# Four reorderings around the opening of a mixture-of-experts stage: gelu, one-hot choices, tile copy, row numbers

## The chip, the core and the metric

The kernel runs on one NeuronCore of a Trainium2 chip. Its engines work side by side from queues of their own, each in the order in which its program is written, and wait for each other on semaphores: TensorE (PE, matrix products; PEld is its weight load), VectorE (DVE), ScalarE (ACT), GpSimd (POOL, which here also issues the indirect transfers) and SyncE (SP, which issues plain transfers). The metric is the device time of one execution in microseconds (us), as the median of several runs.

## The reference, cut to what matters

Four residual layers over 16 batches of 512 rows of 128 numbers, each behind a normalisation. The first three (a mixer, a feed-forward layer and an attention) run before the stretch that is changed. The last is the expert layer:

```python
x = layernorm(x)
scores = x @ expert_tokens.T                     # 8 experts
_, topk_idx = top_k(scores, 2)
for i in range(8):
    w = mean(topk_idx == i)                      # 0, 1/2
    h = gelu(x @ W1[i] + b1[i])                  # 128 -> 512
    h = gelu(h @ W2[i] + b2[i])                  # 512 -> 512
    outputs += (h @ W3[i] + b3[i]) * w           # 512 -> 128
x = x + outputs
```

All of it is in 32 bits.

## The kernel before

**Stages.** Mixer and feed-forward share one loop over the batches, attention and routing a second. Routing normalises the 4 x 128 rows of a batch, scores them, takes the best two experts of each row, counts how many earlier rows went to that expert and so gives each row two places in an internal table `dispatched`; POOL scatters the rows there, each with its row number in column 128. The expert stage then works through that table in tiles of 256 rows, expert by expert, some 67 tiles, the fullest expert first. The last three batches are routed while the first three tiles are already computed: this is the opening, written out by hand at the end of each engine's program, and it lies from about 440 to 505 us.

**One tile.** SP loads it into `xin`, a single buffer. PE transposes it (L1294), ACT copies it as `xh` (`copy_x`, L1014), DVE takes the rest `xl` (`split_x`, L1716). Each product of a layer is three matmuls, high by high, low by high and high by low: layer 1 at L1305 to L1307, layer 2 at L1313 to L1315, layer 3 at L1338 to L1340. ACT applies `gelu1` (L1021) and `gelu2` (L1027); DVE splits their results into a high and a low part (`split1`, `split2`, both at L1721 and L1723). `copy_y` (L1032) adds the bias, PE transposes back (L1346), DVE copies out (`copy_rows`, L1737), and POOL adds the 256 rows to the output in two indirect transfers (`add_rows`, L802). Tile 0 is computed alone; from then on layer 2 of tile g+1 and layer 3 of tile g are interleaved. In layer 2 of tiles 1 and 2 the fourth group of columns is held back: PE begins that layer only when all four `gelu2` of the tile before are done, and DVE begins the next `split1` only when the held group is done.

**Last batches.** `normalise_rows` on ACT (L967 and L960), transposes on PE (L1086), `copy_xT` on ACT (L866), scores (L1232), `best_scores` and `best_experts` on DVE, then `choices_one_hot` and `choices_of_both` (L1563, L1570), `ranks` on PE (L1240), `places`, `chosen_places` and `row_numbers` on DVE (L1576 to L1589), `scatter` on POOL (L747, eight transfers a batch). `make_table` on DVE turns the counts into the table of tiles.

**Row numbers.** They pass through three buffers of 256: `copy_ids` takes them out of `xin` (`ids_next`, L774), `shift_to_mid` (L779) and `shift_to_cur` (L785) hand them on. SP loads tile t once `copy_ids` of tile t-1 is done and tile t-1 is transposed; `copy_rows` waits for `shift_to_cur` of its tile, and that for the transfers of the tile before.

```python
def add_rows(g, ahead, between=None):
    if ahead == 2: copy_ids(g + 2)
    ...            # two indirect transfers, then between()
    if ahead == 2: shift_to_cur(g + 1); shift_to_mid(g + 2)
```

Between two calls of `add_rows` POOL also issues the weights of the expert after the next, 128 x 512 blocks from HBM (`load_weights`, L285 to L290): the third expert's five transfers behind the sixth tile of the first expert, the later ones in two portions inside `expert`.

Of the kernel before, what the change touches and what calls it, by code (L numbers as in the profile page):

```python
# [39 lines left out]
def build(nc, x_in, W1, b1, W2, b2, W3, b3, fw1, fb1, fw2, fb2, Wq, Wk, Wv, Wc, Ltri,  # L40
          expert_tokens, EW1, Eb1, EW2, Eb2, EW3, Eb3, out):
    B, L, D = x_in.shape
# [24 lines left out]
    with ExitStack() as ctx:  # L67
# [587 lines left out]
        def _(pool):  # L655
# [86 lines left out]
            def scatter(i, u, numbers):  # L742
                for m in numbers:
                    k, t = m // T, m % T
                    if m == 0:
                        wait_apart(pool, consts, (r_idx, i + 1))
                    pool.indirect_dma_start(  # L747
                        out=xdisp, out_offset=bass.IndirectOffsetOnAxis(ap=idx[u][:, k, t:t + 1], axis=0),
                        in_=xrow[u][:, t, :], in_offset=None).then_inc(r_scattered[u], 16)
# [20 lines left out]
            def copy_ids(g):  # L770

                moved = [] if isinstance(g, int) and g == 0 else [(m_mid, g)]
                wait_apart(pool, consts, (m_xin, 16 * (g + 1)), *moved)
                pool.tensor_copy(ids_next[:, :], xin[:, :, D].bitcast(I32)).then_inc(m_ids, 1)  # L774

            def shift_to_mid(g):
                taken = [] if isinstance(g, int) and g == 0 else [(m_cur, g)]
                wait_apart(pool, consts, (m_ids, g + 1), *taken)
                pool.tensor_copy(ids_mid[:, :], ids_next[:, :]).then_inc(m_mid, 1)  # L779
# [11 lines left out]

            def add_rows(g, ahead, between=None):

                if ahead == 2:
                    copy_ids(g + 2)
                if ahead == 1:
                    keep_last_ids(g + 1)

                ids_of, rows_of = (ids_last, yout_last) if ahead == 0 else (ids_cur, yout)
                wait_apart(pool, consts, (m_y, g + 1), (m_cur, g + 1))  # L800
                for s in range(S):
                    pool.indirect_dma_start(  # L802
                        out=out, out_offset=bass.IndirectOffsetOnAxis(ap=ids_of[:, s:s + 1], axis=0),
                        in_=rows_of[:, s, :], in_offset=None, compute_op=ALU.add).then_inc(m_added, 16)
                if between is not None:
                    between()
                if ahead == 2:
                    shift_to_cur(g + 1)
                    shift_to_mid(g + 2)
                if ahead == 0:  # L810
                    wait_apart(pool, consts, (m_added, 16 * S * (g + 1)))

            def expert(e, loads):
                n, first = count(pool, TILES_OF, e), count(pool, FIRST_OF, e)
                for t in range(SPLIT_TILES):
                    add_rows(first + t, 2)
                if loads:
                    pool.wait_ge(w_split, PIECES * (e + 2))
                    x = expert_at(pool, e + 2)
                    load_weights(pool, x, 0, w_loaded)  # L820
                add_rows(first + SPLIT_TILES, 2)
                if loads:
                    load_weights(pool, x, 1, w_loaded)
                    load_weights(pool, x, 2, w_loaded)
                with pool.Fori(SPLIT_TILES + 1, n) as t:
                    add_rows(first + t, 2)

            copy_ids(0)
            shift_to_mid(0)
# [6 lines left out]
            scatter(B - 3, 1, range(4, 8))  # L836
            scatter(B - 2, 0, range(0, 4))
            pool.wait_ge(x_stored, 16 * (B + 1))
            add_rows(0, 2, lambda: scatter(B - 2, 0, range(4, 8)))
            add_rows(1, 2, lambda: scatter(B - 1, 2, range(0, 4)))  # L840
            add_rows(2, 2, lambda: scatter(B - 1, 2, range(4, 8)))
            for t in range(3, FULL):
                add_rows(t, 2)
            pool.wait_ge(w_split, 2 * PIECES)
            third_expert = expert_at(pool, 2)
            for third in range(3):
                load_weights(pool, third_expert, third, w_loaded)
            pool.wait_ge(r_table, 1)
            with pool.Fori(FULL, count(pool, TILES_OF, 0)) as t:
                add_rows(t, 2)  # L850
            for e in range(1, NE - 2):
                expert(e, True)
            expert(NE - 2, False)
            n, first = count(pool, TILES_OF, NE - 1), count(pool, FIRST_OF, NE - 1)
            with pool.Fori(0, n - 2) as t:
                add_rows(first + t, 2)
            before_last, final = count(pool, BEFORE_LAST_OF, NE - 1), count(pool, LAST_OF, NE - 1)
            add_rows(before_last, 1)
            add_rows(final, 0)
# [3 lines left out]
        def _(act):  # L863
            def copy_xT(v, n):
                act.wait_ge(xT_done[v], n + 1)
                act.activation(xnT[v][:, :], xT_ps[v][:, :], ACT.Copy).then_inc(xT_copied[v], 1)  # L866
# [97 lines left out]
            def normalise_rows(step, r, u):  # L964
                if u < 2:
                    wait_apart(act, consts, (r_scattered[u], 8 * SCATTERS * (r - u)))
                act.activation(xrow[u][:, :, D].bitcast(I32), ids[:, rows(r * T, T)], ACT.Copy)  # L967
                normalise(step, 1, B + r, x_of(r), xrow[u])
# [43 lines left out]
            def copy_x(g):  # L1012
                act.wait_ge(m_xT, g + 1)
                act.activation(xh[:, :], ex_of(g), ACT.Copy).then_inc(m_xh, 1)  # L1014

            def gelu1(g, p, cs):
                for c in cs:
                    act.wait_ge(m_l1, EC * g + c + 1)
                    if not (isinstance(g, int) and g == 0):
                        act.wait_ge(m_s1, EC * g + c - EC + 1)  # L1020
                    act.activation(g1f[:, c, :], l1_ps[c % 2][:, :], ACT.Gelu, bias=ebias[p][:, c:c + 1])\  # L1021
                        .then_inc(m_g1, 1)

            def gelu2(g, p):
                for c in range(EC):
                    act.wait_ge(m_l2, EC * g + c + 1)
                    act.activation(g2f[:, c, :], l2_of(g, c), ACT.Gelu, bias=ebias[p][:, EC + c:EC + c + 1])\  # L1027
                        .then_inc(m_g2, 1)
# [32 lines left out]
            copy_x(1)  # L1061
            copy_xT(1, 2 * B - 2)
            gelu1(1, 0, (0, 1))
            normalise_rows(B + 2, B - 1, 2)
            gelu2(0, 0)
            gelu1(1, 0, (2, 3))
            copy_xT(1, 2 * B - 1)
            copy_y(0, 0)
            copy_x(2)
            gelu1(2, 0, (0, 1))  # L1070
            for h in range(1, FULL - 2 - SPLIT_TILES):
                tile(h, 0, 0, 0, None, None)
# [336 lines left out]
        def _(dve):  # L1409
# [315 lines left out]
            def split1(g, cs):  # L1725
                if 0 in cs and held_back(g - 1):
                    dve.wait_ge(m_l2, EC * g)
                split_hidden(g, cs, m_g1, g1f, g1h, g1l, m_h1, m_s1)

            def split2(g):  # L1730
                split_hidden(g, range(EC), m_g2, g2f, g2h, g2l, m_h2, m_s2)
# [97 lines left out]
            best_scores(B - 1)  # L1829
            copy_rows(0)  # L1830
            best_experts(B - 1)
            split1(2, (0, 1))
            choices_one_hot(B - 1)
            choices_of_both(B - 1, 1)
            split2(1)
            places(B - 1)
            chosen_places(B - 1)
# [40 lines left out]
```

## Time and profile before

| | us |
|---|---|
| median of 3 runs | 1083.99 (1082.79 to 1084.38) |
| the profiled execution | 1080.74 |
| its span, first to last instruction | 1078.9 |
| PE busy in the span | 1037.3 |
| DVE busy | 850.8 |
| ACT busy | 558.2 |
| POOL busy | 566.3 |

The profiled execution took 1.84 us beside its span, and 3.25 us less than the median of the timed runs. A saving read from the trace is taken off its own time first and off the median then. In the rows below, a timeline row begins with the start in us and the duration; a bracket at its end is how long the engine stood idle before it and who released it. The end of a matmul is modelled, so two starts tell more than an end.

### The profile page before, as it was taken

What the parts mean: (1) busy time and instruction counts of PE and PEld (TensorE: products, weight loads), DVE (VectorE), ACT (ScalarE), POOL (GpSimd) and SP (SyncE); (2) the same over time, 40 slices, a digit from 0 to 9 for tenths busy, and PEclk for the clock granted to TensorE, in tenths of its full rate; (3) what the DMA queues carried; (4) which work ended last, traced back from release to release, by engine and by line L of the source; (5) the groups of instructions that cost most, each with busy time, mean ns of one, the idle gap of its engine ahead of it and who ended that gap; (6) DMA issues with size and microseconds to landing.
All of it is one profiled execution on the core that took longest, in us unless ns stands there. A gap on an engine that the chain in (4) does not pass through costs nothing.

```text
span 1078.9 us, 25586 instructions
## 1 busy us (share of the span) xinstructions
PE 1037.3 (96%) x7495; PEld 901.1 (84%) x7495; DVE 850.8 (79%) x2758; ACT 558.2 (52%) x1271; POOL 566.3 (52%) x633
## 2 busy tenths in 40 slices
PE   5999999999999999889999999999999999999995
PEld 4677776566666666789999999999999999999994
DVE  7999994999999999867676676776776776776663
ACT  4888885455455454544354454544544544544442
POOL 5333333448888888755544445445445444444443
PEclk9999999999999999899999999999999999999998
DMA  5100000011111113233432324224333323322221
GB/s 159 43 1 0 0 0 1 10 33 40 56 53 40 55 51 100 74 100 78 89 51 51 79 46 89 46 41 94 51 50 74 52 50 75 52 30 31 31 30 15
DMA packets 76434, 54.43 MB, mean 50 GB/s; under 512 B 7924, under 2 KB 70600, under 8 KB 76360
## 3 DMA queue, kind: packets, MB, share of 16 engines
q0 software_dynamic: 26176, 26.89, 14.9%
q1 hardware_dynamic: 50184, 26.66, 9.0%
q8 instruction: 34, 0.56, 0.2%
q14 instruction: 40, 0.33, 0.1%
HBM read 26.90 MB, written 26.62 MB: 50 GB/s over the span
## 4 chain that ended last, share of the span: by engine, by line
PE 81%; DVE 8%; issue 3%; ACT 3%; POOL 2%; DMA 1%; DVEq 0%; POOLq 0%; SPq 0%; ACTq 0%
PE ps L1313 11%; PE ps L1315 11%; PE ps L1314 11%; PE ps L1225 9%; PE ps L1178 4%; PE ps L1129 4%; PE ps L1305 3%; PE ps L1338 3%; PE ps L1340 3%; PE ps L1339 3%; PE ps L1306 3%; PE ps L1307 3%; PE ps L1213 2%; PE ps L1142 2%; PE ps L1086 2%
## 5 line engine op out<-in xcount | busy, mean ns | idle before, releaser
L1313 PE MATMUL ps<-g1h,wh 128*128 128x256 f32 x1072 | 313.7, 293 | 2.5 <-ACT region L1027 2.0
L1315 PE MATMUL ps<-g1h,wl 128*128 128x256 f32 x1072 | 301.9, 282 | 0.0
L1314 PE MATMUL ps<-g1l,wh 128*128 128x256 f32 x1072 | 301.4, 281 | 0.0
L802 POOL DMA_INDIRECT out_dram<-region,ids_cur x132 | 210.4, 1594 | 147.5 <-DVE region L1737 108.8
L1313 PEld LDWEIGHTS ps<-g1h,wh 128*128 128x128 f32 x1072 | 201.7, 188 | 3.8 <-issue 2.1
L1314 PEld LDWEIGHTS ps<-g1l,wh 128*128 128x128 f32 x1072 | 202.3, 189 | 0.0
L1315 PEld LDWEIGHTS ps<-g1h,wl 128*128 128x128 f32 x1072 | 201.7, 188 | 0.0
L1032 ACT ACTIVATE region<-ps,ebias 128x256 f32<-128x256 f32 x67 | 31.9, 475 | 241.3 <-PE ps L1340 241.3
L747 POOL DMA_INDIRECT dispatched<-xrow,idx x128 | 130.2, 1017 | 49.5 <-issue 31.5
L1021 ACT ACTIVATE region<-ps,ebias 128x256 f32<-128x256 f32 x268 | 113.0, 475 | 68.3 <-PE ps L1307 68.0
L1225 PE MATMUL ps<-region,tri 128*128 128x512 f32 x256 | 122.0, 599 | 2.0 <-DVE region L1531 1.5
L1723 DVE TENSOR_TENSOR g2l<-region,g2h 128x256 fp32r<-128x256 f32 x268 | 115.4, 431 | 9.2
L1723 DVE TENSOR_TENSOR g1l<-region,g1h 128x256 fp32r<-128x256 f32 x268 | 114.0, 425 | 9.3
L1027 ACT ACTIVATE region<-ps,ebias 128x256 f32<-128x256 f32 x268 | 105.2, 474 | 14.6 <-PE ps L1315 13.9
L537 POOL TENSOR_TENSOR region<-region 128x1024 f32<-128x1024 f32 x48 | 93.0, 1955 | 36.9 <-ACT region L931 36.1
L1721 DVE CAST g2h<-region 128x256 fp32r<-128x256 f32 x268 | 82.6, 308 | 15.1 <-ACT region L1027 13.7
L1531 DVE TENSOR_TENSOR region<-ps,region 128x512 f32<-128x512 f32 x128 | 85.7, 682 | 7.0 <-PE ps L1225 6.9
L1716 DVE TENSOR_TENSOR xl<-ps,xh 128x256 fp32r<-128x256 f32 x67 | 28.5, 425 | 68.7 <-ACT xh L1014 68.5
L1721 DVE CAST g1h<-region 128x256 fp32r<-128x256 f32 x268 | 76.9, 287 | 5.2 <-PE ps L1315 3.4
L1737 DVE COPY region<-ps 128x256 f32<-128x256 f32 x67 | 28.4, 425 | 65.1 <-PE ps L1346 63.7
L449 POOL TENSOR_TENSOR rstd<-veps,neghalf 128x4 f32<-128x4 f32 x33 | 35.9, 1089 | 80.6 <-DVE veps L440 80.6
L1305 PE MATMUL ps<-xh,wh 128*128 128x256 f32 x268 | 77.2, 288 | 0.7 <-DVE xl L1716 0.7
(215 smaller groups left out, 2316.5 us busy)
## 6 DMA issues: line engine op xcount, KB each, us to landing
region<-dispatched SPq DMA_DIRECT2D x67, 132.0 KB
wraw<-in_L_ffn_W_dram POOLq DMA_DIRECT2D x24, 256.0 KB
dispatched<-padrow SPq DMA_DIRECT2D x36, 132.0 KB
xres<-in_L_attn_x_dram SPq DMA_DIRECT2D x16, 256.0 KB, 2.9
out_dram<-xres SPq DMA_DIRECT2D x16, 256.0 KB, 2.4
wraw<-in_L_ffn_W_dram POOLq DMA_DIRECT2D x6, 512.0 KB, 4.4
out_dram<-region,ids_cur POOLq DMA_INDIRECT x132
dispatched<-xrow,idx POOLq DMA_INDIRECT x128, 2.3
```

The lines of the kernel that those rows point to most:

```text
L537: return engine.tensor_tensor(kv[KV_OF[t]].rearrange("p (h e d) -> p h e d", e=HD, d=HD), k4.to_broadcast([P, NH, HD, HD]), v4.to_broadcas ...
L747: pool.indirect_dma_start(out=xdisp, out_offset=bass.IndirectOffsetOnAxis(ap=idx[u][:, k, t:t + 1], axis=0), in_=xrow[u][:, t, :], in_offs ...
L802: pool.indirect_dma_start(out=out, out_offset=bass.IndirectOffsetOnAxis(ap=ids_of[:, s:s + 1], axis=0), in_=rows_of[:, s, :], in_offset=No ...
L1021: act.activation(g1f[:, c, :], l1_ps[c % 2][:, :], ACT.Gelu, bias=ebias[p][:, c:c + 1])\
L1027: act.activation(g2f[:, c, :], l2_of(g, c), ACT.Gelu, bias=ebias[p][:, EC + c:EC + c + 1])\
L1225: pe.matmul(cum_ps[half][:, :], tri[:, :], kv[KV_OF[t]][:, half * HALF:half * HALF + HALF], start=True, stop=True).then_inc(k_cum, 1)
L1305: pe.matmul(bank, wh[p][:, cols], xh[:, :], start=True, stop=False)
L1313: pe.matmul(bank, wh[p][:, at2:at2 + P], g1h[:, k, :], start=(k == 0), stop=False)
L1314: pe.matmul(bank, wh[p][:, at2:at2 + P], g1l[:, k, :], start=False, stop=False)
L1315: last = pe.matmul(bank, wl[p][:, at2:at2 + P], g1h[:, k, :], start=False, stop=(k == EC - 1))
L1721: dve.tensor_copy(gh[:, c, :], gf[:, c, :]).then_inc(hi, 1)
L1723: dve.tensor_tensor(gl[:, c, :], gf[:, c, :], gh[:, c, :].bitcast(F32), ALU.subtract).then_inc(lo, 1)
```

## The change

Four edits, no instruction's work changed:

- ACT: the four `gelu2` of tile 0 stand ahead of normalising the last batch; `copy_xT` of that batch stands behind `copy_y` of tile 0 and `copy_x` of tile 2.
- DVE: the one-hot choices of the last batch stand ahead of the first `split1` of tile 2.
- POOL: `copy_ids` moves from the start of `add_rows(g + 1)` to the end of `add_rows(g)`; tile 2's is written out ahead of the first call, and the loop of the last expert is one turn shorter with that turn written out.

```diff
             def add_rows(g, ahead, between=None):
-                if ahead == 2:
-                    copy_ids(g + 2)
                 if ahead == 1:
                     keep_last_ids(g + 1)
...
-                if ahead == 2:
+                if ahead >= 2:
                     shift_to_cur(g + 1)
                     shift_to_mid(g + 2)
+                if ahead == 3:
+                    copy_ids(g + 3)
...
+            copy_ids(2)
-            add_rows(0, 2, lambda: scatter(B - 2, 0, range(4, 8)))
+            add_rows(0, 3, lambda: scatter(B - 2, 0, range(4, 8)))
...
-            with pool.Fori(0, n - 2) as t:
-                add_rows(first + t, 2)
+            with pool.Fori(0, n - 3) as t:
+                add_rows(first + t, 3)
+            add_rows(count(pool, BEFORE_LAST_OF, NE - 1) - 1, 2)
...
             gelu1(1, 0, (0, 1))
+            gelu2(0, 0)
             normalise_rows(B + 2, B - 1, 2)
-            gelu2(0, 0)
             gelu1(1, 0, (2, 3))
-            copy_xT(1, 2 * B - 1)
             copy_y(0, 0)
             copy_x(2)
+            copy_xT(1, 2 * B - 1)
             gelu1(2, 0, (0, 1))
...
             best_experts(B - 1)
-            split1(2, (0, 1))
             choices_one_hot(B - 1)
             choices_of_both(B - 1, 1)
+            split1(2, (0, 1))
             split2(1)
```

ACT in the opening, before, from the first two `gelu1` of tile 1 to those of tile 2:

```order
L1021 ACTIVATE region<-ps,ebias 128x256 x2
L967 ACTIVATE xrow<-ids 128x4
L960 ACTIVATE xrow<-xres,shift,rstd 128x128 x4
L1027 ACTIVATE region<-ps,ebias 128x256 x4
L1021 ACTIVATE region<-ps,ebias 128x256 x2
L866 ACTIVATE xnT<-ps 128x512
L1032 ACTIVATE region<-ps,ebias 128x256
L1014 ACTIVATE xh<-ps 128x256
L1021 ACTIVATE region<-ps,ebias 128x256 x2
```

The same stretch of ACT now (line numbers are two higher):

```order
L1023 ACTIVATE region<-ps,ebias 128x256 x2
L1029 ACTIVATE region<-ps,ebias 128x256 x4
L969 ACTIVATE xrow<-ids 128x4
L962 ACTIVATE xrow<-xres,shift,rstd 128x128 x4
L1023 ACTIVATE region<-ps,ebias 128x256 x2
L1034 ACTIVATE region<-ps,ebias 128x256
L1016 ACTIVATE xh<-ps 128x256
L868 ACTIVATE xnT<-ps 128x512
L1023 ACTIVATE region<-ps,ebias 128x256 x2
```

The four `gelu2` passed the normalising (two rows of it), and the copy of the batch's transpose fell behind two steps of the tiles.

DVE at the last batch's choices, before, from `copy_rows` of tile 0 to the first split of `gelu2`:

```order
L1737 COPY region<-ps 128x256
L1558 MAX_INDEX ps<-top,ps 128x8 x4
L1721 CAST g1h<-region 128x256
L1723 TENSOR_TENSOR g1l<-region,g1h 128x256
L1721 CAST g1h<-region 128x256
L1723 TENSOR_TENSOR g1l<-region,g1h 128x256
L1563 TENSOR_TENSOR onehot<-ps,iota 128x64
L1570 TENSOR_REDUCE chosen<-onehot 128x32
L1721 CAST g2h<-region 128x256
```

The same stretch of DVE now:

```order
L1739 COPY region<-ps 128x256
L1560 MAX_INDEX ps<-top,ps 128x8 x4
L1565 TENSOR_TENSOR onehot<-ps,iota 128x64
L1572 TENSOR_REDUCE chosen<-onehot 128x32
L1723 CAST g1h<-region 128x256
L1725 TENSOR_TENSOR g1l<-region,g1h 128x256
L1723 CAST g1h<-region 128x256
L1725 TENSOR_TENSOR g1l<-region,g1h 128x256
L1723 CAST g2h<-region 128x256
```

The two rows of choices passed the four rows of the split.

POOL behind the sixth tile, before, from `shift_to_mid` over the third expert's weights to the loop:

```order
L779 COPY ids_mid<-ids_next 128x2
L506 TENSOR_LOAD order
...
L285 DMA wraw<-in_L1_ffn_W1_dram 128x512
...
L290 DMA wraw<-in_L1_ffn_W2_dram 128x512
L503 TENSOR_LOAD table
...
L849 ISA
L774 COPY ids_next<-region 128x2
```

The same place of POOL now:

```order
L779 COPY ids_mid<-ids_next 128x2
L774 COPY ids_next<-region 128x2
L506 TENSOR_LOAD order
...
L285 DMA wraw<-in_L1_ffn_W1_dram 128x512
...
L290 DMA wraw<-in_L1_ffn_W2_dram 128x512
L503 TENSOR_LOAD table
```

The copy of the row numbers passed two reads of tables and five transfers of weights.

## Rows read from the trace of the kernel before

**Rows 1.** The page: busy time of PE, its share and its instructions
```profile
PE 1037.3 (96%) x7495; PEld 901.1 (84%) x7495; DVE 850.8 (79%) x2758; ACT 558.2 (52%) x1271; POOL 566.3 (52%) x633
```

**Rows 2.** PE's waits, whole span: us in total, times, longest us
```profile
PE ps L1313 <- ACT region L1027: 2.0, 1, 2.0
...
PE ps L1294 <- DMA region<-dispatched: 1.5, 1, 1.5
PE ps L1240 <- DVE chosen L1570: 1.5, 1, 1.5
```

**Rows 3.** Timeline of PE, opening and sixth tile: start, duration
```profile
456.49 0.28 PE L1315 MATMUL ps<-g1h,wl 128*128 128x256 f32 x1
...
459.44 0.36 PE L1313 MATMUL ps<-g1h,wh 128*128 128x256 f32 x1 [1.97 <-ACT region L1027]
...
466.12 0.38 PE L1305 MATMUL ps<-xh,wh 128*128 128x256 f32 x1 [0.71 <-DVE xl L1716]
...
478.41 0.39 PE L1305 MATMUL ps<-xh,wh 128*128 128x256 f32 x1
...
537.04 0.44 PE L1294 MATMUL ps<-ident,region 128*128 128x128 f32 x2 [1.49 <-DMA region<-dispatched]
```

**Rows 4.** Timeline of ACT, opening
```profile
456.21 1.65 ACT L960 ACTIVATE xrow<-xres,shift,rstd 128x128 f32<-128x128 f32 x4 [1.15 <-issue]
457.77 1.53 ACT L1027 ACTIVATE region<-ps,ebias 128x256 f32<-128x256 f32 x4
...
464.38 0.60 ACT L866 ACTIVATE xnT<-ps 128x512 f32<-128x512 f32 x1 [4.35 <-PE ps L1086]
```

**Rows 5.** Timeline of DVE, opening
```profile
458.25 0.29 DVE L1721 CAST g2h<-region 128x256 fp32r<-128x256 f32 x1
...
462.20 0.20 DVE L1576 TENSOR_TENSOR ps<-ps,carry 128x32 f32<-128x32 f32 x1 [1.21 <-PE ps L1240]
...
462.90 0.28 DVE L1721 CAST g1h<-region 128x256 fp32r<-128x256 f32 x1
...
465.64 0.42 DVE L1716 TENSOR_TENSOR xl<-ps,xh 128x256 fp32r<-128x256 f32 x1 [1.33 <-ACT xh L1014]
...
470.80 0.36 DVE L1721 CAST g1h<-region 128x256 fp32r<-128x256 f32 x1 [1.52 <-PE ps L1315]
...
472.40 0.22 DVE L1563 TENSOR_TENSOR onehot<-ps,iota 128x64 f32<-128x64 uint32 x1
...
472.79 0.28 DVE L1721 CAST g2h<-region 128x256 fp32r<-128x256 f32 x1
...
477.93 0.42 DVE L1716 TENSOR_TENSOR xl<-ps,xh 128x256 fp32r<-128x256 f32 x1
...
482.26 0.29 DVE L1721 CAST g1h<-region 128x256 fp32r<-128x256 f32 x1 [1.89 <-PE ps L1315]
```

**Rows 6.** Timeline of POOL, opening and sixth tile
```profile
463.77 0.96 POOL L747 DMA_INDIRECT dispatched<-xrow,idx  x1 [4.81 <-DVE idx L1589]
466.97 0.97 POOL L747 DMA_INDIRECT dispatched<-xrow,idx  x1 [2.25 <-issue]
...
479.45 0.40 POOL L785 COPY ids_cur<-ids_mid 128x2 int32<-128x2 int32 x1
...
493.35 1.60 POOL L802 DMA_INDIRECT out_dram<-region,ids_cur  x1 [2.52 <-DVE region L1737]
...
527.15 0.18 POOL L779 COPY ids_mid<-ids_next 128x2 int32<-128x2 int32 x1 [0.15 <-POOL ids_cur L785]
...
531.98 0.26 POOL L774 COPY ids_next<-region 128x2 int32<-128x2 int32 x1
```

**Rows 7.** The chain of waits, 455 to 545 us: start, duration, what
```profile
532.46 4.54 DMA region<-dispatched
```

**Rows 8.** The tile `dispatched`: durations in ns, min/median/max
```profile
L747 POOL DMA_INDIRECT dispatched<-xrow,idx x128: 954/962/1437, 235.2 to 501.1; - x128
```

**Rows 9.** Windows: stretch, length, busy of PE, PEld, DVE, ACT, POOL, PEclk, DMA, GB/s
```profile
444.00:448.00 4.00, 3.73 (x16) 3.45 (x17) 3.04 (x10) 1.03 (x3) 3.10 (x3) 0.50 0.20 51
```

More of the change, by code:

```diff
@@ L820, in expert @@
                     load_weights(pool, x, 0, w_loaded)
-                add_rows(first + SPLIT_TILES, 2)
+                add_rows(first + SPLIT_TILES, 3)
                 if loads:
@@ L825, in expert @@
                 with pool.Fori(SPLIT_TILES + 1, n) as t:
-                    add_rows(first + t, 2)
+                    add_rows(first + t, 3)
             copy_ids(0)
@@ L838, in _ @@
             pool.wait_ge(x_stored, 16 * (B + 1))
-            add_rows(0, 2, lambda: scatter(B - 2, 0, range(4, 8)))
-            add_rows(1, 2, lambda: scatter(B - 1, 2, range(0, 4)))
-            add_rows(2, 2, lambda: scatter(B - 1, 2, range(4, 8)))
+            copy_ids(2)
+            add_rows(0, 3, lambda: scatter(B - 2, 0, range(4, 8)))
+            add_rows(1, 3, lambda: scatter(B - 1, 2, range(0, 4)))
+            add_rows(2, 3, lambda: scatter(B - 1, 2, range(4, 8)))
             for t in range(3, FULL):
-                add_rows(t, 2)
+                add_rows(t, 3)
             pool.wait_ge(w_split, 2 * PIECES)
@@ L849, in _ @@
             with pool.Fori(FULL, count(pool, TILES_OF, 0)) as t:
-                add_rows(t, 2)
+                add_rows(t, 3)
             for e in range(1, NE - 2):
@@ L854, in _ @@
             n, first = count(pool, TILES_OF, NE - 1), count(pool, FIRST_OF, NE - 1)
-            with pool.Fori(0, n - 2) as t:
-                add_rows(first + t, 2)
+            with pool.Fori(0, n - 3) as t:
+                add_rows(first + t, 3)
+            add_rows(count(pool, BEFORE_LAST_OF, NE - 1) - 1, 2)
             before_last, final = count(pool, BEFORE_LAST_OF, NE - 1), count(pool, LAST_OF, NE - 1)
```

## The prediction, made before the changed kernel ran

> **What bounds the kernel now.** I read the busy line of the page first, then PE's waits, then the timelines of the four engines at each wait that the change can touch. PE is busy 96% of the span [rows 1], so time can only be won where PE stands still or where its clock is down. The waits view names three stalls that the edits aim at, each of them occurring once in the whole execution [rows 2]: layer 2 of tile 1 stands 2.0 us for the last `gelu2` of tile 0, the ranks of the last batch stand 1.5 us for the choices, and one of some 67 tile transposes stands 1.5 us for its load. A fourth, 0.71 us before layer 1 of tile 2, stands in the timeline [rows 3]. Together 5.6 us. That is the most that the four edits can give at PE; the question is how much of it comes back as a wait for DVE or POOL.
>
> **`gelu2` ahead of the normalising (ACT).** Before, four scalings of 1.65 us in all, from 456.21, stand in front of four `gelu2` of 1.53 us [rows 4]. The last product that those need starts at 456.49 and lasts 0.28 [rows 3]. Behind `gelu1` the four `gelu2` can now follow the products as they come; the last begins at about 456.9 and takes a quarter of 1.53 plus its drain, so it is done near 457.4. PE stopped at 459.44 - 1.97 = 457.47 [rows 3], so this wait goes nearly whole: 1.9 to 2.0 us. The normalising starts 1.1 us later instead; its reader on PE is the transpose whose copy ACT began at 464.38 [rows 4], and even 2.5 us earlier that is far behind the new end at 459.1. That cover is enough, and nothing is paid.
>
> **`copy_xT` behind two tile steps (ACT).** Before, ACT stands 4.35 us until the batch's transposes are done and copies them for 0.60 us from 464.38 [rows 4]; `copy_y` and `copy_x` queue behind it, and DVE stands 1.33 us for `xh` at 465.64, PE 0.71 us for `xl` at 466.12 [rows 5, 3]. In the new order `copy_x` waits for the tile's transpose alone, which PE does first. What then comes last before `split_x` is DVE's own queue. It ended `split2` of tile 0 at 462.20 - 1.21 = 460.99, having begun at 458.25; the end does not move, because DVE comes to it only then [rows 5]. What goes is the 1.21 us for the ranks, since those came 462.20 - 459.44 = 2.76 us behind PE's restart and so come near 460.2 now, ahead of 460.99. So `split1` of tile 1 begins at 462.90 - 1.21 = 461.69 and ends at 465.64 - 1.33 - 1.21 = 463.10, and `xl` is done 0.42 later, at 463.52 instead of 466.06: 2.54 us earlier. By PE alone the two waits give 1.97 + 0.71 = 2.68. I take **2.5 us** at this point, DVE being the later.
>
> **Choices ahead of the split (DVE).** The two instructions take 472.79 - 472.40 = 0.39 us and move into DVE's idle 1.52 us in front of 470.80 [rows 5]; there they cost nothing. The ranks no longer stand for them, and PE gets its 1.5 us. But from 470.80 to `xl` of tile 3 at 477.93 DVE has no gap of note: it splits, splits, places, splits. Its chain gets shorter by the 0.39 us and by some 0.1 us for `xh`, not by 1.5. Layer 1 of tile 3 follows `xl` at once, at 478.41 (477.93 + 0.42 is 478.35) [rows 3, 5]. So of the 1.5 us about 1.0 comes back as waits of PE for DVE's splits in layer 3 of tile 1 and in layer 2 of tile 2. By PE alone the opening would now stand at 2.5 + 1.5 = 4.0; by DVE it stands at **3.0 us**, and I take that.
>
> **What POOL allows.** `copy_rows` of tile 1 on DVE waits for `shift_to_cur`, at 479.45 and 0.40 long, behind eight scatters and two adds; the split that PE waits for next stands behind that copy, at 482.26 [rows 5, 6]. With 3.0 us off, DVE wants to begin this split at 479.26. POOL's run starts with the row numbers, 1.21 us earlier than 463.77, so `shift_to_cur` ends at 479.85 - 1.21 = 478.64, and the copy of about 0.42 us at 479.06. That is 0.2 us in time: the saving fits, but only just. One round later POOL stood 2.52 us for DVE before 493.35 [rows 6], so a shift of 3.0 against its own 1.21 leaves 0.7 us for the way from one round to the next; that fits as well. Bounds of this term: if POOL's 2.25 us of "issue" in front of 466.97 [rows 6] ended at the same time as before, whatever stands ahead of it, `shift_to_cur` would not move, the split would begin at 480.27 or so, and 1.0 of the 3.0 us would be lost. If POOL had no such stall, it would never be late. I take the middle, a stall that moves with POOL, as its place in POOL's own queue of transfers suggests. The Trainium skill (Runtime: NRT & Kernel Launch, Instruction fetch mechanics) says that an engine fetches its program in blocks while it runs, and that a taken branch can force a wait; no row says what this stall is, and by that rule too it would move with POOL.
>
> **Row numbers ahead of the weights (POOL).** In a row without weights between, the copy stands where it stood, directly behind `shift_to_mid`. Ahead of the sixth tile's five transfers it moves from 531.98 to just behind 527.15 + 0.18, say 527.5: 4.5 us earlier [rows 6]. SP then loads the tile at about 528 instead of 532.46. That load took 4.54 us beside the weights [rows 7]; even at this length it lands at 532.5, and PE asks at 537.04 - 1.49 = 535.55 [rows 3]. The wait goes whole: **1.5 us**. Behind POOL's moved step, the five weight transfers go out about 0.3 us later, which nobody waits for within this expert; the adds of that tile go out when they did. What is late next is the row numbers for `copy_rows` of that tile: they come 3.0 us earlier and PE 4.5. The idle time of POOL ahead of a round, 2.52 us at 493.35 [rows 6], is more than that 1.5, so I cost it at nothing, and at 0.5 if that cover is thinner beside the weights. At the later experts' weights no tile waited [rows 2], so there the edit gives nothing. The written-out turn before the last tile adds a table read on POOL, in a stretch in which POOL waits for DVE.
>
> **How the numbers follow.** 3.0 + 1.5 = 4.5 us. The span goes from 1078.9 to 1074.4, the profiled execution from 1080.74 to 1076.2, and the median from 1083.99 to **1079.5**; a saving of stalls should be the same in both. Every stretch outside keeps its times, since no instruction ahead of 455 us moves.
>
> **The rivals.** First, **POOL does not follow**: its row numbers stay where they are, DVE's copy waits, 3.5 us are left, 1080.5. For it: the margin is 0.2 us. Against it: POOL waited 4.81 us for just this `idx` [rows 6]. Second, **the load stays late**: SP's load goes out early but meets other traffic, and only the opening's 3.0 us are left, 1081.0. Against it stands the sum above, with 3.0 us to spare. Third, **DVE is not the bound**: its instructions of 0.36 us where 0.28 is usual [rows 5] run faster beside a POOL in another phase, and PE gets its 4.0 + 1.5 = 5.5 us, 1078.5. Fourth, **POOL is starved**: DVE now works without gaps while POOL issues nine transfers up to `shift_to_cur`. A transfer of 962 ns took up to 1437 [rows 8]; nine times 0.475 is 4.3 us, and against POOL's 1.2 it would be 3.1 us later than before, the split 1.0 us later than 482.26 and the saving 1.5 - 1.0 = 0.5: 1083.5. It decides once nine transfers lose 1.4 us together. Against it: the median of 128 such transfers stands 8 ns above their fastest, with DVE at work beside most of them. The Trainium skill (SBUF — State Buffer, on the "DVE blocks DMA" trap) says that a transfer issued by GpSimd can't write its descriptors while DVE holds the port that the two share, and gives 620 ns alone and 3100 beside a copy; by that nine transfers would lose an estimated 22 us and the kernel would be slower. The median in rows 8 speaks against that strength here. Fifth, on the other side, **the clock**: from 444 to 448 us PE was granted 0.50, its lower level of 1.2 GHz, after a stretch in which it waited often [rows 9]. Another such stretch behind 459 costs half its length; from 13.4 us on it eats the 4.5 and 2.2 more, and 14 us of it would give 1086.5. Against it: PE's waits in the opening get fewer.
>
> **Chances.** Forecast 0.52, POOL does not follow 0.17, load stays late 0.08, DVE not the bound 0.10, POOL starved 0.08, the clock 0.05. A measurement of this kernel can tell about 0.2%, 2.2 us, from no change. The first four are faster by more than that, 0.87 together; I move 0.05 of it to "the same" for the runs' own spread of 1.6 us. That makes faster 0.82, same 0.13, slower 0.05. The range takes in the first four with that spread: 1077.4 to 1082.2.
>
> **What would show it.** Right: PE's wait for L1027 and for the choices gone; layer 1 of tile 2 about 2.5 us and of tile 3 about 3.0 us earlier; new short waits of PE for DVE's splits between those two; `shift_to_cur` about 1.2 us earlier, with `copy_rows` of tile 1 now behind it; no wait for a tile's load near 533. Wrong: a wait of PE over 0.5 us behind that copy (POOL), a load wait that stays, layer 1 of tile 3 earlier by 4 us (DVE was no bound), scatters well over 962 ns (starved), or a granted clock below 1 behind 455.

## The result and the profile after

The changed kernel takes 1078.83 us (median of 5 runs, 1077.82 to 1080.27) against 1083.09 us before (5 runs, 1081.43 to 1084.38): ratio 0.9960, 95% interval 0.9947 to 0.9974, or 4.3 us less. Timed again later, against its own runs of before, it was 1078.51 against 1083.04, ratio 0.9951 (0.9933 to 0.9969), 4.5 us less. The forecast of 4.5 us less is met, inside its range and on its side; the first interval reaches from 2.8 to 5.7 us, so the times alone say little about the single terms. Below the sum, one step failed: POOL, which the forecast cost at nothing, had the last word in the opening, and that term came out 0.4 us smaller. DVE's chain was mis-sized the other way.

First a trap. The two profiled spans differ by 0.3 us only, 1078.9 and 1078.6. The page of the changed kernel (busy line, and the clock granted in 40 slices of the span) and its windows view (length, busy of PE, PEld, DVE, ACT, POOL, PEclk, DMA, GB/s) say why:

```profile
PE 1040.4 (96%) x7495; PEld 902.4 (84%) x7495; DVE 850.6 (79%) x2758; ACT 558.6 (52%) x1271; POOL 566.9 (53%) x633
...
PEclk9899999999999999899999999999999999999998
```

```profile
20.00:40.00 20.00, 16.77 (x72) 11.61 (x72) 15.45 (x70) 14.60 (x25) 6.79 (x6) 0.83 0.39 112
```

The same window of the kernel before:

```profile
20.00:40.00 20.00, 16.24 (x82) 11.70 (x81) 17.67 (x77) 16.51 (x27) 6.88 (x7) 1.00 0.39 112
```

From 20 to 40 us this execution was granted 0.83 where the one before had 1.00, over 400 us ahead of the first instruction that the change moves. At 50 us it is 2.4 us late, and at the opening 2.64: the first two `gelu1` of tile 1 start at 456.77 instead of 454.13. All later comparisons are therefore made from the start of these two `gelu1` ("from the start" below), and a time of after is read with 2.64 taken off. Lines of the code have moved by up to 2: L1313 is now L1315, L1737 is L1739, L1721 is L1723.

**PE.** The waits view of after, 455 to 560 us (us in total, times, longest):

```profile
PE ps L1315 <- DVE g1l L1725: 2.7, 4, 0.9
PE ps L1340 <- DVE g2l L1725: 0.7, 1, 0.7
```

The waits for `gelu2`, for the choices, for `xl` and for the load [rows 2, 3] are all gone, 5.6 us. In their place stand five waits for splits of DVE, 3.4 us. Four of them, with the other starts that are used below, in the timeline (start, duration, last bracket the idle time and its releaser):

```profile
460.09 0.36 PE L1315 MATMUL ps<-g1h,wh 128*128 128x256 f32 x1
...
466.06 0.28 PE L1307 MATMUL ps<-xh,wh 128*128 128x256 f32 x1
...
476.12 0.39 PE L1315 MATMUL ps<-g1h,wh 128*128 128x256 f32 x1 [0.51 <-DVE g1l L1725]
...
482.49 0.39 PE L1315 MATMUL ps<-g1h,wh 128*128 128x256 f32 x1 [0.78 <-DVE g1l L1725]
...
503.63 0.38 PE L1315 MATMUL ps<-g1h,wh 128*128 128x256 f32 x1 [0.94 <-DVE g1l L1725]
...
535.40 0.38 PE L1296 MATMUL ps<-ident,region 128*128 128x128 f32 x2
...
540.88 0.38 PE L1315 MATMUL ps<-g1h,wh 128*128 128x256 f32 x1 [0.49 <-DVE g1l L1725]
```

**ACT** now does the four `gelu2` (L1029) ahead of the scalings (L962) and the tile's `xh` ahead of the batch's copy (L868):

```profile
458.38 1.57 ACT L1029 ACTIVATE region<-ps,ebias 128x256 f32<-128x256 f32 x4 [0.77 <-PE ps L1317]
...
459.92 1.65 ACT L962 ACTIVATE xrow<-xres,shift,rstd 128x128 f32<-128x128 f32 x4
...
465.04 0.60 ACT L868 ACTIVATE xnT<-ps 128x512 f32<-128x512 f32 x1
```

**DVE** no longer waits for the ranks (L1578) nor for `xh` (L1718); it waits for POOL's row numbers instead, at three `copy_rows` (L1739), those of tiles 1, 3 and 7. The answers to [rows 5]:

```profile
463.39 0.19 DVE L1578 TENSOR_TENSOR ps<-ps,carry 128x32 f32<-128x32 f32 x1
...
465.40 0.42 DVE L1718 TENSOR_TENSOR xl<-ps,xh 128x256 fp32r<-128x256 f32 x1
...
470.64 0.29 DVE L1723 CAST g1h<-region 128x256 fp32r<-128x256 f32 x1 [1.00 <-PE ps L1317]
...
476.64 0.42 DVE L1718 TENSOR_TENSOR xl<-ps,xh 128x256 fp32r<-128x256 f32 x1
...
481.35 0.43 DVE L1739 COPY region<-ps 128x256 f32<-128x256 f32 x1 [3.09 <-POOL ids_cur L785]
...
502.42 0.42 DVE L1739 COPY region<-ps 128x256 f32<-128x256 f32 x1 [1.80 <-POOL ids_cur L785]
...
539.65 0.42 DVE L1739 COPY region<-ps 128x256 f32<-128x256 f32 x1 [2.84 <-POOL ids_cur L785]
```

**POOL**, the answers to [rows 6]: it waits for DVE once, for `idx`, and from there to 503 us no more. Its 2.25 us of "issue" has moved with it.

```profile
464.94 0.96 POOL L747 DMA_INDIRECT dispatched<-xrow,idx  x1 [3.35 <-DVE idx L1591]
468.15 0.97 POOL L747 DMA_INDIRECT dispatched<-xrow,idx  x1 [2.25 <-issue]
...
481.05 0.20 POOL L785 COPY ids_cur<-ids_mid 128x2 int32<-128x2 int32 x1
...
492.90 1.60 POOL L800 DMA_INDIRECT out_dram<-region,ids_cur  x1 [0.52 <-issue]
...
502.11 0.20 POOL L785 COPY ids_cur<-ids_mid 128x2 int32<-128x2 int32 x1
...
527.31 0.19 POOL L774 COPY ids_next<-region 128x2 int32<-128x2 int32 x1 [0.15 <-POOL ids_mid L779]
...
539.36 0.19 POOL L785 COPY ids_cur<-ids_mid 128x2 int32<-128x2 int32 x1 [2.78 <-DMA out_dram<-region,ids_cur]
```

How the gain runs through the kernel is best seen at the tile transposes (L1296), one per tile. In us from the start, with tiles counted from 0; the load that waited 1.49 us at 537.04 [rows 3] is that of tile 9. "8 to 10" is the time between two transposes and so does not depend on the start.

| trace | tile 2 | tile 3 | tile 6 | 8 to 10 | tile 11 |
|---|---|---|---|---|---|
| before | 9.40 | 22.82 | 54.20 | 19.88 | 101.12 |
| after | 7.41 | 18.46 | 51.57 | 19.21 | 97.94 |
| after, second trace | 7.43 | 19.08 | 51.52 | 18.41 | 97.06 |
| after, third trace | 7.41 | 18.63 | 51.71 | 18.21 | 97.07 |

Tile 3 gains 3.7 to 4.4 us, but tile 6 only 2.5 to 2.7. Something between them takes back more than one us. That is what most of the experiments are about. The first trace stands out at tile 11: it is 3.2 us ahead of before there, the two others 4.1.

### The profile page after: what moved, and what is told of

It is laid out like the page before. It is cut to its first block, busy times and chain, and to the rows that moved or that the text cites. A ratio compares the mean times of both kernels' runs of the same rounds, so it can differ in the third digit from the quotient of the medians.

```text
span 1078.6 us, 25626 instructions
## 1 busy us (share of the span) xinstructions
PE 1040.4 (96%) x7495; PEld 902.4 (84%) x7495; DVE 850.6 (79%) x2758; ACT 558.6 (52%) x1271; POOL 566.9 (53%) x633
## 4 chain that ended last, share of the span: by engine, by line
PE 79%; DVE 8%; POOL 4%; issue 4%; ACT 3%; DMA 1%; DVEq 0%; POOLq 0%; ACTq 0%
PE ps L1315 11%; PE ps L1317 11%; PE ps L1316 11%; PE ps L1227 9%; PE ps L1131 4%; PE ps L1180 4%; PE ps L1307 3%; PE ps L1340 3%; PE ps L1342 3%; PE ps L1309 3%; PE ps L1308 3%; PE ps L1341 3%; PE ps L1215 2%; POOL dispatched L747 2%; PE ps L1144 2%
## 5 line engine op out<-in xcount | busy, mean ns | idle before, releaser
L1315 PE MATMUL ps<-g1h,wh 128*128 128x256 f32 x1072 | 313.9, 293 | 2.7 <-DVE g1l L1725 2.7
L1315 PEld LDWEIGHTS ps<-g1h,wh 128*128 128x128 f32 x1072 | 201.8, 188 | 4.5 <-ACT region L1029 2.2
L1029 ACT ACTIVATE region<-ps,ebias 128x256 f32<-128x256 f32 x268 | 105.5, 476 | 16.8 <-PE ps L1317 16.2
L1723 DVE CAST g2h<-region 128x256 fp32r<-128x256 f32 x268 | 82.7, 308 | 14.6 <-ACT region L1029 12.1
L1739 DVE COPY region<-ps 128x256 f32<-128x256 f32 x67 | 28.4, 424 | 70.1 <-PE ps L1348 62.1
L1718 DVE TENSOR_TENSOR xl<-ps,xh 128x256 fp32r<-128x256 f32 x67 | 28.4, 424 | 64.9 <-ACT xh L1016 64.9
L1723 DVE CAST g1h<-region 128x256 fp32r<-128x256 f32 x268 | 77.3, 288 | 2.8 <-ACT region L1023 1.7
L1340 PE MATMUL ps<-g2h,wh 128*128 128x256 f32 x268 | 76.7, 286 | 1.5 <-DVE g2l L1725 1.2
```

What stands on the lines that cost most here:

```text
L1315: pe.matmul(bank, wh[p][:, at2:at2 + P], g1h[:, k, :], start=(k == 0), stop=False)
L1340: pe.matmul(l3_ps[:, :], wh[p][:, at3:at3 + D], g2h[:, k, :], start=(k == 0), stop=False)
L1723: dve.tensor_copy(gh[:, c, :], gf[:, c, :]).then_inc(hi, 1)
```

## The experiments

**1. The two edits of ACT alone** (before, with these).

```diff
+gelu2(0, 0)
 normalise_rows(B + 2, B - 1, 2)
-gelu2(0, 0)
...
-copy_xT(1, 2 * B - 1)
 copy_y(0, 0)
 copy_x(2)
+copy_xT(1, 2 * B - 1)
```

> The kernel before with the two edits on ScalarE alone. Measured in the trace from the start of the first two gelu1 of tile 1 (454.13 before, 456.77 after) to the transpose of tile 6: 54.20 us before, 51.57 after. Theory (POOL is the new bound of the opening: DVE's copy_rows of tiles 1 and 3 waits for the row numbers): these two edits alone bring all of it, 51.6 us, since POOL's row numbers start about 1.4 us earlier just as after, although the choices wait of 1.5 us stays. Rival (DVE's chain of splits is the bound, as predicted): 52.0 to 52.2, the 0.4 us of the choices missing. In time: 2.6 us below before by the theory, about 2.1 by the rival.

Measured: tile 6 at 51.94, tile 3 at 19.75; 1080.44 us (8 runs), ratio 0.9971 (0.9959 to 0.9984). The number lies between the two expectations and so decides nothing. `copy_rows` of tiles 1 and 3 waited 2.41 and 1.80 us for POOL. What follows: most of the opening's gain is here, and the other edits add 0.2 to 0.4 us at tile 6. The load of tile 9 was waited for 0.82 us in this trace, not 1.49, without the edit that removes this wait, and 8 to 10 took 19.33.

**2. The choices alone.**

```diff
-split1(2, (0, 1))
 choices_one_hot(B - 1)
 choices_of_both(B - 1, 1)
+split1(2, (0, 1))
```

> The kernel before with the choices ahead of the split, alone. Theory (POOL is the bound): the 1.5 us wait for the choices goes from PE, but copy_rows of tile 1 then waits for shift_to_cur, which has not moved, and tile 6 is transposed 54.1 to 54.2 us behind the first gelu1 of tile 1, as before: a gain of 0.0 to 0.1 us. Rival (DVE chain): 53.8, a gain of 0.4 us. Second rival (PE alone): 52.7, a gain of 1.5 us.

Measured: tile 6 at 53.31, a gain of 0.89 us that none of the three expectations gave, and 1084.39 us (12 runs), ratio 1.0001 (0.9991 to 1.0011): no change. The way of the 0.89 us stands in the timelines of DVE and POOL: `copy_rows` of tile 2, which PE releases, comes 0.91 earlier from the start than before (37.12 instead of 38.03), and POOL's first add of that tile, which waits for it, with it.

```profile
494.58 0.42 DVE L1737 COPY region<-ps 128x256 f32<-128x256 f32 x1
...
495.77 1.60 POOL L802 DMA_INDIRECT out_dram<-region,ids_cur  x1 [0.86 <-DVE region L1737]
```

In the profiled execution the gain went at tile 9. The timeline of PE there, and the windows view behind it:

```profile
540.17 0.44 PE L1294 MATMUL ps<-ident,region 128*128 128x128 f32 x2 [2.19 <-DMA region<-dispatched]
```

```profile
540.00:545.00 5.00, 4.83 (x28) 4.83 (x29) 0.89 (x3) 1.34 (x3) 0.56 (x3) 0.66 0.14 32
```

The load of tile 9 was waited for 2.19 us instead of 1.49, and from 540 to 545 us PE was granted 0.66 of its clock, a mix of the 1.2 and 2.4 GHz levels, so that 8 to 10 took 22.00 us: 0.7 more by the wait and 1.4 behind it. This execution was the slowest of the twelve (1085.67 us), so that it does not explain their median. Whether the edit pays beside the one that takes the load wait away was not tried by itself.

**3. The row numbers alone** (POOL's part of the change).

```diff
 def add_rows(g, ahead, between=None):
-    if ahead == 2:
-        copy_ids(g + 2)
...
+    if ahead == 3:
+        copy_ids(g + 3)
```

> The kernel before with the row numbers copied at the end of add_rows, alone. Up to tile 8 nothing moves. Theory: the transpose of tile 9 no longer waits (it comes 1.5 us earlier), but copy_rows of tile 7 then waits over 2 us for shift_to_cur and PE stands about 0.5 us for the split behind it; from tile 8's transpose to tile 10's 19.2 us, against 19.88 before: a gain of 0.65. Rival (that new wait comes only from the opening's shift): no such wait, 18.0 us and a gain of 1.5 to 1.9.

Measured: 8 to 10 takes 18.56, 1.32 us less than before and midway between the two expectations; 1081.77 us (12 runs), ratio 0.9985 (0.9975 to 0.9995). The timeline of DVE shows the wait that the theory wanted, but 0.64 us shorter than in after, and no wait of PE over 0.3 us behind it:

```profile
540.41 0.42 DVE L1739 COPY region<-ps 128x256 f32<-128x256 f32 x1 [2.20 <-POOL ids_cur L785]
```

So the load wait goes whole, a wait for the row numbers of tile 7 comes in its place on DVE, and most of that is covered.

**4. A second row buffer for the first tiles**, on top of the whole change. `copy_rows` of tile g (1 to 3) then waits only for the adds of the tile two before.

```diff
+yout_odd, at = carve(at, S, D)
...
-if to is yout:
+if isinstance(g, int) and 1 <= g <= 3:
+    to = yout_odd if odd(g) else yout
+    dve.wait_ge(m_cur, g)
+elif to is yout:
     dve.wait_ge(m_cur, g + 1)
```

> The changed kernel with a second buffer for the output rows of tiles 1 and 3, so that copy_rows of tiles 1 to 3 waits for the adds two tiles back and not one. Theory (POOL's rounds gate DVE there): copy_rows of tile 1 waits no more (3.09 us after), nor that of tile 3 (1.80), and tile 6 is transposed about 50.3 us behind the first gelu1 of tile 1 (54.20 before, 51.57 after): 1.2 us won. POOL's own rounds stay about 10 us and may hold the load of a tile instead: then less. Rival (DVE's chain): 51.5, nothing won.

Measured: tile 6 at 49.95, 4.25 us ahead of before. The timeline of DVE, `copy_rows` of tiles 1 to 3, has no wait for POOL left:

```profile
478.56 0.42 DVE L1747 COPY region<-ps 128x256 f32<-128x256 f32 x1 [0.16 <-PE ps L1353]
...
491.08 0.42 DVE L1747 COPY region<-ps 128x256 f32<-128x256 f32 x1
...
500.06 0.42 DVE L1747 COPY region<-ps 128x256 f32<-128x256 f32 x1
```

1077.53 us (5 runs), ratio 0.9945 (0.9931 to 0.9958). The theory holds, with 1.6 us where 1.2 was expected: in the changed kernel it is POOL's rounds that hold back the tiles up to tile 6.

**5. The weights in two portions**, on top of the whole change: the adds of tile 5 stand behind the first two of the five weight transfers instead of ahead of all.

```diff
-for t in range(3, FULL):
+for t in range(3, FULL - 1):
     add_rows(t, 3)
...
-for third in range(3):
-    load_weights(pool, third_expert, third, w_loaded)
+load_weights(pool, third_expert, 0, w_loaded)
+add_rows(FULL - 1, 3)
+load_weights(pool, third_expert, 1, w_loaded)
+load_weights(pool, third_expert, 2, w_loaded)
```

> The changed kernel with the third expert's weights issued in two portions: two transfers behind the adds of tile 4, three behind those of tile 5. Theory (the removed load wait was partly given back because POOL's adds of tile 6 stand behind five weight transfers and land late beside them, so that copy_rows of tile 7 waits 2.84 us): that wait falls to about 1.3 us or less, PE's 0.49 us behind it goes, and from tile 8's transpose to tile 10's pass 18.0 to 18.3 us (19.88 before, 19.21 after). Rival (the adds are late for another reason, such as the load that now goes out early): 18.9 to 19.2. In time 0.8 us below the changed kernel by the theory.

Measured: `copy_rows` of tile 7 no longer waits for POOL (timeline of DVE), yet 8 to 10 takes 18.53:

```profile
536.18 0.42 DVE L1741 COPY region<-ps 128x256 f32<-128x256 f32 x1 [1.56 <-PE ps L1350]
```

That lies between the two expectations. Against the first trace of after (19.21) it is a gain, against its two other traces (18.41, 18.21) a small loss. 1077.77 us (6 runs), ratio 0.9940 (0.9919 to 0.9962); from after this can't be told apart.

**6. Both 4 and 5.**

> The second row buffer of the opening and the two portions of weights together. If the two gates are independent: tile 6 transposed 49.9 to 50.0 us behind the first gelu1 of tile 1 as with the second buffer alone, 18.0 to 18.3 us from tile 8 to tile 10, in time 2.0 to 2.6 us below the changed kernel. If the second moves with the first (more lead makes the POOL gate at tile 7 worse), 18.6 or more from tile 8 to 10 and nothing beyond the second buffer's gain.

Measured: tile 6 at 49.89 and 8 to 10 in 18.29, as expected; 1077.90 us (6 runs), ratio 0.9946 (0.9925 to 0.9967), less than expected. A new wait stands where the gain arrives, for the load of tile 6 (timeline of PE):

```profile
505.58 0.44 PE L1303 MATMUL ps<-ident,region 128*128 128x128 f32 x2 [0.66 <-DMA region<-dispatched]
```

**7. The changed kernel once more.**

> The changed kernel once more, for how far a profile repeats. From the first gelu1 of tile 1 to tile 6's transpose 51.6 us within 0.2 if the opening is set by POOL's fixed round; from tile 8 to tile 10 between 18.5 and 19.2 if the landing of the adds beside the weights varies, as it did (2.05 us of waiting in the run with the POOL edit alone, 2.78 in the changed kernel). No half-clock stretch at 20 to 40 us if that was chance.

Measured: tile 6 at 51.52, though tile 3 came at 19.08, 0.62 later than in the first trace. Two casts of DVE were slow again (0.37 and 0.49 us), the opening lost half a microsecond by it at tile 3, and tile 6 did not notice. 8 to 10 took 18.41. From 20 to 40 us the clock was 0.83 again, which had been expected not to come back. The one run took 1078.95 us.

**8. `gelu2` ahead alone.**

```diff
+gelu2(0, 0)
 normalise_rows(B + 2, B - 1, 2)
-gelu2(0, 0)
```

> The kernel before with the four gelu2 ahead of the normalising, alone; copy_xT stays ahead of copy_y and copy_x. PE's 1.97 us wait for gelu2 goes. By the prediction's step the wait of PE for xl of tile 2 stays (0.7 us), so layer 1 of tile 2 comes about 2.0 us earlier and not 2.8 as with both edits; tile 3's transpose 2.2 to 2.5 us earlier (3.07 with both). At tile 6 theory (POOL's round is the bound) says 2.0 to 2.4, little less than the 2.26 with both; if ScalarE's order still counted there, 1.5 or less.

Measured: tile 3 at 20.58 (2.24 us ahead of before), tile 6 at 51.69, 2.51 us ahead; 1080.76 us (one run). This one edit gives at tile 6 what the whole change gives. Here too `copy_rows` of tile 2 waits for PE and not for POOL, and comes 2.53 us earlier from the start.

**9 and 10. The changed kernel and number 6, timed side by side.**

> The changed kernel again, timed beside the next one on one chip: 4.0 to 4.6 us below the kernel before (0.9958 to 0.9963), as at first. Tile 6 transposed 51.5 to 51.7 us behind the first gelu1 of tile 1 whatever DVE's casts take, since POOL's round sets it.

> Second row buffer and two portions of weights, timed beside the changed kernel. Theory (two gates of POOL, both removed): 1.6 us less to tile 6 and 0.1 to 0.9 us less from tile 8 to tile 10, so 1.7 to 2.5 us below the changed kernel and 0.994 of the kernel before. Rival (the gain of the opening is given back later): within 0.8 us of the changed kernel.

Measured: after 1078.51 us (6 runs), ratio 0.9951 (0.9933 to 0.9969), tile 6 at 51.71; both 1077.54 us (6 runs), ratio 0.9945 (0.9926 to 0.9964), tile 6 at 50.08. The traces hold 1.6 us between them at tile 6, the medians 1.0, which lies between the two expectations, and the intervals overlap: by the times alone this is not resolved.

**11 and 12. The change without its two middle edits**, `copy_xT` and the choices: once as it is, once with the second row buffer of number 4.

```diff
+copy_xT(1, 2 * B - 1)
 copy_y(0, 0)
 copy_x(2)
-copy_xT(1, 2 * B - 1)
...
+split1(2, (0, 1))
 choices_one_hot(B - 1)
 choices_of_both(B - 1, 1)
-split1(2, (0, 1))
```

> The changed kernel without copy_xT behind the tile steps and without the choices ahead of the split: gelu2 ahead and the row numbers at the tile's end are left. Times are from the start of the first two gelu1 of tile 1. Theory (at tile 6 the opening is bound by POOL's rounds, and only gelu2 ahead lets POOL start earlier): the transposes of tile 3 come at 20.4 to 20.8, 1.6 to 2.1 later than in the changed kernel, but those of tile 6 at 51.5 to 51.8 as in the changed kernel (51.5 to 51.7), and the whole time is that of the changed kernel to 0.3 us, 4 to 5 us below the kernel before. Rival (the later tiles need what the two other edits bring): tile 6 at 53 or later, the time 1 to 2 us above the changed kernel.

> The same kernel with the second row buffer for the first tiles, so that copy_rows of tiles 1 to 3 waits for the adds of the tile two before. Theory (without POOL's gate the bound at tile 6 is PE and DVE, to which copy_xT and the choices do bring something): tile 6 comes 30.9 to 31.2 behind tile 3, at 51.3 to 51.7, so the buffer gives 0.0 to 0.3 here, against 1.6 in the changed kernel (49.9 to 50.1). Rival (the buffer alone brings its 1.6 us, whatever the other edits do): tile 6 at 50.1 or earlier.

Measured: number 11 has tile 3 at 20.73, 1.7 to 2.3 us later than after, and tile 6 at 51.84, 0.1 to 0.3 later; 8 to 10 takes 18.37. 1079.61 us (6 runs), ratio 0.9966 (0.9954 to 0.9978), 0.8 to 1.1 us above the medians of after where 0.3 had been expected, but with an interval that overlaps both of theirs. Number 12 has tile 6 at 50.93, between the expectations; 1078.13 us (4 runs), ratio 0.9952 (0.9936 to 0.9967). `copy_rows` of tile 3 on DVE, in 11 and then in 12:

```profile
502.89 0.42 DVE L1739 COPY region<-ps 128x256 f32<-128x256 f32 x1 [1.20 <-POOL ids_cur L785]
```

```profile
501.10 0.42 DVE L1747 COPY region<-ps 128x256 f32<-128x256 f32 x1
```

These kernels make a square, of tile 6 in us from the start (the last cell has numbers 4, 6 and 10; 6 and 10 also have the two portions, and number 4 alone 49.95):

| | row numbers gate `copy_rows` | second row buffer |
|---|---|---|
| without the two middle edits | 51.84 | 50.93 |
| with them | 51.52 to 51.71 | 49.89 to 50.08 |

The two middle edits are worth 0.1 to 0.3 us at tile 6 behind POOL's gate, and 0.8 to 1.0 without it. The buffer is worth 0.9 alone and 1.4 to 1.8 with them. My figure for number 12 missed because I took the way from tile 3 to tile 6 over from number 4, 30.9 us; there it was 30.1, and the step from tile 3 to tile 4 makes the difference (12.05 against 12.85 us). Why that step is shorter where tile 3 comes later was not tried.

## Why the prediction was right, and where it was wrong

**What POOL allows: the step that failed.** It took POOL's row numbers as a condition with 0.2 us in hand at tile 1 and 0.7 one round later, cost them at nothing, and let DVE set the opening. At tile 1 the arithmetic held: `shift_to_cur` came 1.04 us earlier where 1.2 was said. One round later it did not. In every trace with the old buffer the way to tile 6 leads through `shift_to_cur` of tile 3 (POOL, L785, at 502.11 both before and after). Times from the start:

| trace | `shift_to_cur` of tile 3 | transpose of tile 6 | between |
|---|---|---|---|
| before | 47.98 | 54.20 | 6.22 |
| after | 45.34 | 51.57 | 6.23 |
| after, second and third | 45.29, 45.49 | 51.52, 51.71 | 6.23, 6.22 |
| 1, the edits of ACT | 45.72 | 51.94 | 6.22 |
| 2, the choices | 47.08 | 53.31 | 6.23 |
| 3, the row numbers | 48.24 | 54.48 | 6.24 |
| 5, two portions | 45.59 | 51.81 | 6.22 |
| 8, `gelu2` | 45.46 | 51.69 | 6.23 |
| 11, `gelu2` and row numbers | 45.62 | 51.84 | 6.22 |

In ten traces tile 6 comes 6.22 to 6.24 us behind that copy, whether tile 3 came at 18.5 or at 22.8. The trace before had this already, in a row that I did not read, the `copy_rows` of tile 3 in the timeline of DVE:

```profile
502.41 0.42 DVE L1737 COPY region<-ps 128x256 f32<-128x256 f32 x1 [1.19 <-POOL ids_cur L785]
```

So POOL was late at this point before the change too, and PE paid for it: its step from tile 5 to tile 6 took 9.96 us, the one before it 9.08 (8.98 in number 12, without the gate).

What an edit of the opening is worth at tile 6 is therefore what it brings this copy, and there are two ways to it. In before and in numbers 2, 3, 8 and 11, POOL waits 0.86 to 2.52 us for `copy_rows` of tile 2, which PE releases, and the copy follows POOL's first add of that tile by 8.77 us. There what PE gains up to tile 2 goes on to tile 6 whole (0.91 and 0.89 us in number 2, 2.53 and 2.51 in number 8). In the three traces of after and in numbers 1 and 5, POOL waits for nobody from `idx` to the copy, and what PE and DVE gain beyond that is lost on it; number 4 wins 1.6 us by taking this gate away.

In after, POOL gained 1.47 us because `idx` came earlier (8.17 instead of 9.64; predicted 1.21). Its wait of 2.52 us [rows 6] is now 0.52 of "issue", so only 2.0 of it could be used, and its transfers took back 0.4 ahead of the first add of tile 2 and 0.45 behind it. That add comes 3.09 us earlier, close to the forecast of 3.0; the copy then follows by 9.21 instead of 8.77, and tile 6 gains 2.63. The 0.45 is one scatter, the third of that round, beside DVE's split of weights, in the timelines of POOL and DVE of after, then of before:

```profile
499.44 1.41 POOL L747 DMA_INDIRECT dispatched<-xrow,idx  x1 [0.30 <-issue]
499.32 1.29 DVE L1713 TENSOR_TENSOR wl<-wraw,wh 128x512 fp32r<-128x512 f32 x2
```

```profile
499.89 0.96 POOL L747 DMA_INDIRECT dispatched<-xrow,idx  x1 [0.30 <-issue]
499.87 1.34 DVE L1711 TENSOR_TENSOR wl<-wraw,wh 128x512 fp32r<-128x512 f32 x2
```

In the five traces in which POOL waits for nobody this scatter begins 0.11 to 0.13 us behind the start of that split and takes 1.39 to 1.42; in the five others of the table it begins 0.01 to 0.03 behind it and takes 0.96. The two go together in ten traces; that the one causes the other was not tried.

**`gelu2`: right.** PE's wait of 1.97 us is gone, layer 2 of tile 1 starts 1.99 us earlier (460.09 - 2.64 = 457.45 against 459.44), and the normalising behind it cost nothing that can be seen.

**`copy_xT`: right at its place, worth little at the end.** `xl` of tile 2 comes at 462.76 instead of 465.64, 2.9 us earlier where 2.5 was said, and layer 1 of tile 2 2.7 earlier.

**The choices: the DVE chain was mis-sized.** `xl` of tile 3 was to come 3.0 us earlier; it came 3.9 earlier (474.00 against 477.93), as the third rival had it. From the first cast to the end of `xl` DVE took 6.42 us (470.64 to 477.06) instead of 7.55 (470.80 to 478.35). Of the 1.13 us, 0.39 are the choices, as predicted; some 0.5 are casts of 0.36 to 0.49 us that had been slow before, and in this trace were not. The second trace has slow casts there again. Layer 1 of tile 3 came 3.75 us earlier (477.30 - 2.64 = 474.66 against 478.41), close to the 4 of the prediction's sign that DVE was no bound. The third rival named the mechanism, but not that POOL would take its gain back: PE's wait of 0.78 us at 482.49, behind `copy_rows` of tile 1, is the prediction's own sign for POOL.

**Row numbers ahead of the weights: right in mechanism, in size mostly.** `copy_ids` ran at 527.31, the load wait went whole. 8 to 10 takes 18.2 to 18.6 in nine of the ten traces that have the edit, 1.3 to 1.7 us less than before, for a term of 1.5. In the tenth, after's first, it takes 19.21: there `shift_to_cur` waited 2.78 us for the adds to land beside the weights, `copy_rows` of tile 7 waited 2.84 us and PE 0.49. I had costed that cover at nothing and at 0.5 if thinner; thinner is what it is in that trace, there by 0.8. That the term fits so well is in part luck, as it was read from one trace: without the edit the load waited 0.82, 1.49, 1.56 and 2.19 us in four traces (numbers 1, before, 8 and 2).

**The other rivals.** POOL did follow: its stall of 2.25 us moved with it. It was not starved in the fourth rival's sense: scatters have a median of 963 ns, against 962 in [rows 8] (the tile's durations, ns, min/median/max).

```profile
L747 POOL DMA_INDIRECT dispatched<-xrow,idx x128: 955/963/1437, 237.6 to 501.2; - x128
```

But its transfers did lose 0.8 us up to `shift_to_cur` of tile 3. That rival's threshold of 1.4 us was too high: the margin of 0.2 already contains POOL's own lead of 1.2, so a loss counts from 0.2 on.

The Trainium skill (SBUF — State Buffer, the "DVE blocks DMA" trap) would have a transfer of POOL wait while DVE runs an op such as an fp32 copy within SBUF. DVE has work beside 127 of the 128 scatters before and 125 after, and the median moved by 1 ns; at the size of that trap no trace here shows it. The clock stayed at 1.00 from 455 to 570 us in after; in number 2 it fell to 0.66 behind a wait of 2.19 us.

**The sum.** Opening 2.6 instead of 3.0, the load 1.3 to 1.7 for 1.5: 3.9 to 4.3 us, against 4.1 at tile 11 in two traces, 3.2 in the first, and 4.3 and 4.5 in the timed runs. The total met the forecast because one term was somewhat too large and the other about right, the latter in part by luck; it is not evidence for DVE as the bound of the opening, and that reading was wrong.

## What to carry to other kernels

When an edit shortens waits of the bound engine, follow the gain past the edit to the next point where a slower engine hands something over, and look there for a wait that the old trace already has: here 1.19 us on DVE, unread, marked the point that every gain of the opening had to pass. Then ask what that engine itself waits for: as long as it waits for the edited chain the gain passes whole, and from there on its own work sets the price. Two events at a constant distance in traces that differ in everything else (6.22 to 6.24 us in ten) named the gate here, which PE's list of waits did not show. Where two executions differ ahead of the first moved instruction, compare from a common event and not from the span.

The lowest median measured is that of the second row buffer for the first tiles (number 4): 1077.53 us, 1.0 to 1.3 below the medians of after; its trace has 1.6 us at tile 6, and the times do not separate the two. Numbers 5, 6 and 10 (1077.54 to 1077.90 us) are not told apart from it either.

## What the runs showed of the hardware that I had not expected

DVE's casts of 128x256 take 0.28 us, but some beside a transfer that POOL issues take longer. In the trace before, from 470 to 1060 us, 28 of 343 such casts beside an indirect transfer took over 0.32 us, up to 0.64; of 177 without one none took over 0.30. In the other traces some casts beside POOL's weight transfers are slow as well. Over all fourteen, 359 of 4758 beside an indirect transfer and 76 of 226 beside a weight transfer alone took over 0.32, and of 2290 with neither none took over 0.31. Two of the slow ones, from the timeline of DVE:

```profile
471.53 0.49 DVE L1721 CAST g1h<-region 128x256 fp32r<-128x256 f32 x1
...
473.45 0.48 DVE L1721 CAST g2h<-region 128x256 fp32r<-128x256 f32 x1
```

So either side can pay: these casts of DVE, or the scatter of 1.41 us above. What decides it was not tried.

POOL's stall of 2.25 us between two scatters stood at the same instruction, 2.24 or 2.25 long, in all fourteen traces, and moved with POOL. No row says what it is. And the stretch from 20 to 40 us, which is the same program in all kernels, was granted anything from 0.66 to 1.00 of the clock, 0.83 in eight of the fourteen traces and 1.00 in three; what decides that stayed open.
